# Cross-attention on one core: late stores placed between a tile's transposing DMAs

**Trace summary.** The page is one execution under the profiler, slowest core; times in us unless marked ns, Lnnn a source line. Parts: engine busy times, 40 slices in busy tenths (PEclk is TensorE's granted clock), DMA queues, the critical chain, the costliest instruction groups (busy, mean ns, idle before and its releaser), DMA issues.

```text
span 642.2 us, 10890 instructions
## 1 busy us (share of the span) xinstructions
PE 598.7 (93%) x3498; PEld 523.4 (81%) x3498; DVE 486.0 (76%) x1044; ACT 405.6 (63%) x1082; POOL 408.3 (64%) x467
## 2 busy tenths in 40 slices
PE   8989988879899999999979999999899999999997
PEld 7778867768789897898868988779778887789886
DVE  4758877658778788886877787885778877886884
ACT  3757755547657676665756666665666766775771
POOL 5275641796559665596644956669555976578661
PEclk9999999999989999999989999999999999999999
DMA  6034495655643855557673444245543324433351
GB/s 184 31 53 103 101 178 126 143 142 117 113 103 76 178 114 112 121 125 120 111 132 66 79 113 81 67 66 136 88 89 79 80 79 80 112 67 61 63 63 43
DMA packets 152267, 64.19 MB, mean 100 GB/s; under 512 B 135495, under 2 KB 149523, under 8 KB 152211
## 3 DMA queue, kind: packets, MB, share of 16 engines
q1 hardware_dynamic: 151922, 62.51, 47.4%
q10 hardware_dynamic: 288, 0.98, 0.4%
HBM read 27.15 MB, written 11.93 MB: 61 GB/s over the span
## 4 chain that ended last, share of the span: by engine, by line
PE 45%; DVE 21%; DMA 14%; POOL 9%; SPq 4%; issue 3%; ACT 3%; POOLq 0%; DVEq 0%; ACTq 0%
DMA turned<-joined 11%; DVE mx L1050 7%; PE tbank L801 7%; PE ring L671 5%; PE pv L879 5%; DVE wt_lo L1182 5%; PE pv L880 5%; PE pv L881 5%; PE ring L672 5%; PE ring L673 5%; POOL joined L591 5%; PE ring L890 3%; ACT wt_hi L1017 1%; ACT weights L922 1%; SPq L466 1%
## 5 line engine op out<-in xcount | busy, mean ns | idle before, releaser
L922 ACT ACTIVATE weights<-ring,neg_max 128x512 f32<-128x512 f32 (+1 forms) x309 | 200.5, 661 | 59.8 <-DVE neg_max L1054 56.0
L1050 DVE TENSOR_REDUCE mx<-ring 128x1 f32<-128x512 f32 (+1 forms) x309 | 191.3, 653 | 62.0 <-PE ring L673 61.1
L591 POOL COPY joined<-turned 128x768 uint16<-128x768 uint16 x124 | 126.2, 1058 | 147.2 <-DMA turned<-joined 147.1
L1017 ACT ACTIVATE wt_hi<-tbank 128x512 fp32r<-128x512 f32 (+1 forms) x219 | 126.1, 576 | 147.1 <-PE tbank L801 82.6
L1182 DVE TENSOR_TENSOR wt_lo<-tbank,wt_hi 128x512 fp32r<-128x512 f32 (+3 forms) x219 | 131.7, 613 | 24.8 <-ACT wt_hi L1017 24.4
L801 PE MATMUL tbank<-ident,weights 128*128 128x128 f32 (+1 forms) x803 | 125.8, 273 | 22.6 <-DVE wt_lo L1182 22.2
L801 PEld LDWEIGHTS tbank<-ident,weights 128*128 128x128 f32 (+1 forms) x803 | 94.9, 141 | 61.4 <-issue 39.2
L671 PE MATMUL ring<-ctxT_hi,q_hi 128*128 128x512 f32 (+1 forms) x309 | 134.4, 435 | 3.2 <-DVE xT_lo L1066 2.6
L879 PE MATMUL pv<-wt_hi,ctx_hi 128*128 128x384 f32 (+1 forms) x341 | 125.5, 368 | 6.0 <-POOL wt_lo L599 3.0
L599 POOL TENSOR_TENSOR wt_lo<-joined,wt_hi 128x384 fp32r<-128x384 f32 x124 | 114.4, 945 | 16.5 <-ACT wt_hi L1008 10.5
L583 POOL COPY joined<-weights 128x768 uint16<-128x768 uint16 x124 | 99.8, 831 | 31.2 <-ACT weights L922 27.0
(11 more groups left out here) (133 smaller groups left out, 632.7 us busy)
## 6 DMA issues: line engine op xcount, KB each, us to landing
q_hi<-q_store_hi SPq DMA_DIRECT2D x28, 200.0 KB, 4.2
q_lo<-q_store_lo SPq DMA_DIRECT2D x28, 200.0 KB, 4.2
ctx_in<-in_ctx_dram SPq DMA_DIRECT2D x7, 704.0 KB
recip_rows<-recip_line SPq DMA_DIRECT2D x24, 192.0 KB, 4.2
q_store_hi<-stage SPq DMA_DIRECT2D x16, 200.0 KB, 2.9
q_store_lo<-stage SPq DMA_DIRECT2D x16, 200.0 KB, 3.7
q_store_hi<-stage SPq DMA_DIRECT2D x16, 150.0 KB, 2.7
q_store_lo<-stage SPq DMA_DIRECT2D x16, 150.0 KB, 3.0
```

The source lines that it names most:

```text
L591: pool.tensor_copy(words.rearrange("p (k h) -> p h k", h=2), source[:, :, :].rearrange("p (h s) r -> p h (s r)", h=2)).then_inc(joined_don ...
L922: done = act.activation(weights[:, t % 2, START[c]:START[c] + WIDTH[c]], src[:, 0:WIDTH[c]], ACT.Exp, bias=neg_max[:, t:t + 1], accum_out= ...
L1017: act.activation(wt_hi[g % 2][:, CS * c:CS * c + CS, at:at + r], tbank[k % TBANKS][:, :, 0:r], ACT.Copy).then_inc(wt_hi_done, 1)
L1050: dve.tensor_reduce(mx[:, t, c:c + 1], src[:, 0:WIDTH[c]], AX.X, ALU.max).then_inc(chunk_max, 1)
```

**Starting point.**

- median of 3 runs: 646.07 us (642.11 to 649.9)
- the profiled execution: 644.21 us
- its span: 642.2 us
- TensorE matmul (PE) busy: 598.7 us, 93%
- VectorE (DVE) busy: 486.0 us, 76%
- ScalarE (ACT) busy: 405.6 us, 63%
- GpSimd (POOL) busy: 408.3 us, 64%
- mean granted TensorE clock: 0.992

**Computes.**

```python
# x (8,100,128), ctx (8,1444,128), 16 heads of 64, all float32
qh = (x @ W_qs).reshape(8, 100, 16, 64)
kh = (ctx @ W_ks).reshape(8, 1444, 16, 64)
vh = (ctx @ W_vs).reshape(8, 1444, 16, 64)
attn = softmax(einsum('bqhd,bkhd->bhqk', qh, kh) / 8.0)
out  = einsum('bhqk,bkhd->bqhd', attn, vh).reshape(8, 100, 1024) @ fc_w + fc_b
z = out + x
y = (z - mean(z)) * rsqrt(var(z) + 1e-5) * ln_g + ln_b
```

**Patch.** SP no longer issues a group's reciprocal store, the spread and the late query stores ahead of the next group's first transposing DMA. It issues the transposes of quarters 0 and 1, then the query stores of the step before and the reciprocal store, then quarters 2 and 3, then the spread. The query stores of steps in which no group ends stay where they were, and so does the end of the last batch. The query loads of a step still stand ahead of the transposes of the next one. The context transposes go from steps 5, 7 and 9 to 6, 8 and 10, and the query projections of batches 1 to 3 from steps 6, 8 and 10 to 5, 7 and 9.

```diff
-NEXT_CTX = {5: [("ctxT", 0)], 7: [("ctxT", 1)], 9: [("ctxT", 2)]}
+NEXT_CTX = {6: [("ctxT", 0)], 8: [("ctxT", 1)], 10: [("ctxT", 2)]}
...
-Q_STEPS += [(1, t) for t in (6, 8, 10)] + [(2, t) for t in (0, 1, 2, 3, 6, 8, 10)] + [(3, t) for t in (0, 1, 2, 3, 6, 8)]
+Q_STEPS += [(1, t) for t in (5, 7, 9)] + [(2, t) for t in (0, 1, 2, 3, 5, 7, 9)] + [(3, t) for t in (0, 1, 2, 3, 5, 7)]
...
-            def spread_reciprocals(b, g, first):
+            def store_reciprocals(b, g):
                 n = len(GROUPS[g])
                 sp.wait_ge(recip_ready, b * NG + g + 1)
                 sp.dma_start(recip_line[g, 0:P * n].rearrange("(p t) -> p t", t=n),
                              recip[:, GROUPS[g].start:GROUPS[g].stop]).then_inc(recip_stored, 16)
+
+            def spread_reciprocals(b, g, first):
+                n = len(GROUPS[g])
                 sp.wait_ge(recip_stored, b * 16 * NG + 16 * (g + 1))
...
-            def turn_parts(n):
-                for p in range(PARTS):
-                    sp.wait_ge(halved, n * PARTS + (p + 1))
-                    if n * PARTS + p >= TURNED_BUFS:
-                        sp.wait_ge(joined_done, n * PARTS + p + 1 - TURNED_BUFS)
-                    sp.dma_start_transpose(...).then_inc(turned_done[p], 16)
+            def turn_part(n, p):
+                sp.wait_ge(halved, n * PARTS + (p + 1))
+                if n * PARTS + p >= TURNED_BUFS:
+                    sp.wait_ge(joined_done, n * PARTS + p + 1 - TURNED_BUFS)
+                sp.dma_start_transpose(...).then_inc(turned_done[p], 16)
+
+            def side_stores(kind, t):
+                for what, n in sides(kind, t):
+                    if what == "Q":
+                        store_queries(n)
...
                     if t in by_dma(kind):
-                        turn_parts(dma_tile(b, kind, t))
+                        n = dma_tile(b, kind, t)
+                        bb, gg = (b, g - 1) if g else (b - 1, NG - 1)
+                        turn_part(n, 0)
+                        turn_part(n, 1)
+                        side_stores(*((kind, t - 1) if t else (min(b - 1, LOOP), TILES - 1)))
+                        store_reciprocals(bb, gg)
+                        turn_part(n, 2)
+                        turn_part(n, 3)
+                        spread_reciprocals(bb, gg, bb == 0)
...
-                    if t == GROUPS[group_of(t)].stop - 1:
-                        spread_reciprocals(b, group_of(t), kind == 0)
-                    for what, n in sides(kind, t):
-                        if what == "Q":
-                            store_queries(n)
+                    if t + 1 < TILES and t + 1 not in GROUP_STARTS:
+                        side_stores(kind, t)
+                    elif kind == LAST and t == TILES - 1:
+                        side_stores(kind, t)
+                        store_reciprocals(b, g)
+                        spread_reciprocals(b, g, False)
```

More of the change, by code:

```diff
@@ L486, in _ @@
             CTX_STEP = 3
-            def turn_parts(n):
-                for p in range(PARTS):
-                    sp.wait_ge(halved, n * PARTS + (p + 1))
-                    if n * PARTS + p >= TURNED_BUFS:
-                        sp.wait_ge(joined_done, n * PARTS + p + 1 - TURNED_BUFS)
-                    sp.dma_start_transpose(turned_halves[(n * PARTS + p) % TURNED_BUFS][:, :, :], halves[p])\
-                      .then_inc(turned_done[p], 16)
+            GROUP_STARTS = [group.start for group in GROUPS]
+            def turn_part(n, p):
+                sp.wait_ge(halved, n * PARTS + (p + 1))
+                if n * PARTS + p >= TURNED_BUFS:
+                    sp.wait_ge(joined_done, n * PARTS + p + 1 - TURNED_BUFS)
+                sp.dma_start_transpose(turned_halves[(n * PARTS + p) % TURNED_BUFS][:, :, :], halves[p])\
+                  .then_inc(turned_done[p], 16)
+            def side_stores(kind, t):
+                for what, n in sides(kind, t):
+                    if what == "Q":
+                        store_queries(n)
             def body(b, kind):
                 for t in range(TILES):
+                    g = group_of(t)
                     if t in by_dma(kind):
-                        turn_parts(dma_tile(b, kind, t))
+                        n = dma_tile(b, kind, t)
[7 more added lines that the diff above has]
+                        spread_reciprocals(bb, gg, bb == 0)
                     if t == CTX_STEP and kind != LAST:
```

**Estimate beforehand.** TensorE, busy 93% of the span, was taken to set the pace. About half of its 22.2 us wait would return, the rest being matmul work: 646.1 - 10 = 636 us, 8 in 10 between 626 and 646.

**After the run.** The kernel now needs 4.1% less time.

| | before | after |
|---|---|---|
| median | 644.09 us (4 runs) | 616.03 us (4 runs, 615.4 to 621.2) |
| ratio | | 0.9594, 95% interval 0.9544 to 0.9643 |
| span of the profiled execution | 642.2 us | 614.0 us |
| its time | 644.21 us | 616.01 us |
| mean granted TensorE clock | 0.992 | 0.999 |

On another chip the same pair took 637.01 and 618.35 us, a ratio of 0.9692 (0.9655 to 0.9729). So the gain is 19 to 28 us, depending on the chip. A ratio is taken from the fast runs of both kernels and is not the quotient of the two medians; here the two differ by up to 0.8%.

A forecast was written before the change was run, and what follows sets the result against it.

The forecast's parts named there:

- the turned weights make TensorE's holes: Group boundaries: VectorE stands 39.2 us for POOL's join, TensorE 22.2 us for VectorE's wt_lo; the change acts on these waits.
- About 5 us sooner with query stores: Group boundaries with query stores: the first two transposes should start about 5 us sooner.
- 1.5 to 2.5 us without: Group boundaries without query stores: the first two transposes should start about 1.5 to 2.5 us sooner.
- of TensorE's 22.2 us: TensorE's wait for VectorE's wt_lo: about half of 22.2 us comes back, entered as 10 us off the total.
- the exponentials, the banks and the later halves still bind: Reason only about half of TensorE's 22.2 us returns: ScalarE's exponentials, the banks and the later halves; no separate size.
- the rest of the time is matmul work that stays: TensorE, busy 93% of the span: time outside the recovered wait is matmul work and does not change.
- moving the context transposes only moves work: Context transposes shifted to other steps: work only moves, with no gain entered in the sum.
- the third and fourth transposes stay near their old times: Group boundaries: behind the reciprocal or late query store, they start near their old times; ScalarE needs them three steps on.
- stay ahead: Boundary without query stores: two query loads stand between store and transpose (377.03 to 381.13, 4.1 us) and remain there.
- The way to the other side: Query store's wait holds later halves; low halves late, 0.5 us per boundary, 660 us; slower by over 1%: 0.07.
- the spread, about 7 us later: Reciprocals spread about 7 us later, but are used a group, some 17 us, on.

**Why the prediction had the sign and missed the size.**

The main cause is SP's order: the first two transposing DMAs of a group no longer stand behind stores that wait for something. With the new order alone, the steps left where they were, the kernel took 621.3 us beside 646.3 (ratio 0.9558, 0.9486 to 0.963). VectorE's wait for the joined weights fell from 39.2 to 6.0 us and TensorE's wait for the low halves from 22.2 to 5.2 us. The step shift alone took 653.7 us beside the same 646.3 (1.0057, 1.0009 to 1.0105). The order does not act by one hold alone. With only the reciprocal store and the wait for its landing put back ahead of the first transpose, most of the gain stayed: 621.0 us beside 640.7 (0.9733, 0.9664 to 0.9801).

The prediction said 636 us (626 to 646), a gain of 10. Measured were 616.0 us, a gain of 28 (19 on another chip, 637.0 to 618.4). Point by point:

- That the turned weights make TensorE's holes, and that an earlier start of the first two transposes closes them: right. VectorE's wait for the join is 6.3 us in the changed kernel, and the transposing DMAs fell from 11% to 1% of the chain that ended last.
- "About 5 us sooner with query stores": about right. From the last batch's output mean to the transposes ahead of step 9 of batch 3 it was 25.2 us (297.3 to 322.5) and is 19.3 us (283.6 to 302.9). "1.5 to 2.5 us without": low. At the boundary before step 3 of batch 6, in the loop, the first transpose stood 13.8 us ahead of the mean and now stands 17.5 us, 3.7 us sooner. Counted from the end of POOL's first word split of a tile, the first transpose came on average 4.7 us late at the 15 boundaries of batches 0 to 3 and now comes 0.8 us late; at the other 16 it was 3.1 us and is 0.03 us.
- The step that failed first is the term of the sum "of TensorE's 22.2 us", its wait for VectorE's low halves, "about half comes back". 17.5 us came back (22.2 to 4.7). The reasons given for half, that the exponentials, the banks and the later halves still bind, were not weighed by any row, and nothing of the kind took their place: the loop leaves TensorE 3.9 us idle in 211.6.
- The second is "the rest of the time is matmul work that stays". TensorE's busy time fell by 7.1 us (598.7 to 591.6) with the same 3498 matmuls. A hole of 3.71 us at 328 us was followed by some 6 us at half clock, and one of 2.36 us at 175 us by 0.56 of the clock from 177 to 180 us. The mean granted clock rose from 0.992 to 0.999, which over 642 us is an estimated 4.5 us. The other 2.6 us stay open; 1.2 of them lie in the loop (208.9 to 207.8 us), where both traces have a clock of 1.00. The Trainium skill, TensorE: Matmul & The Clock Gate, Part 1, says that the array's default is the throttled clock and activity releases it. The trace agrees: 0.50 right after the hole, 1.00 again some 6 us later.
- The third, in the traces alone: "moving the context transposes only moves work". With the order alone TensorE still stood up to 2.8 us for the next context in step 5, and the clock was 0.75 from 140 to 144 us; with the steps shifted as well, that wait (2.4 us in the kernel before) is gone. In the time a gain of the shift is not shown: the ratio is 0.9558 with the order alone, and 0.9594 and 0.9692 on two chips with both.
- The waits and the busy time together, from the two traces: 17.5 (low halves by VectorE) + 7.1 (busy) + 2.4 (context) + 1.9 (low halves by POOL, 3.0 to 1.1) - 1.3 (attended, 2.9 to 4.2) = 27.6 of the 28.2 us between the spans.
- That the third and fourth transposes stay near their old times: wrong where it was read. At the boundary in batch 3 the third starts 22.5 us after the mean, 5.4 us sooner than before (27.9) and ahead of the old first one (25.2). With the order alone it is 24.2 us, so most of this is the order and 1.7 us the shift, by which no query is projected in step 8 any more.
- Which hold costs was read as one thing, and it differs by batch. In the loop, which stores no queries, the prediction saw that the query loads "stay ahead" of the transposes and missed that they were themselves held by the reciprocals, and so stood right in front. With the loop's loads issued ahead of the reciprocals in the kernel before, and nothing else changed, an interval took 70.2 us, as short as the changed kernel's 70.5 on the same chip, and the kernel took 633.4 us beside 637.0 (0.9938, 0.9898 to 0.9978). The kernel before had 73.2 us in its one trace, of another run. In the early batches neither store makes the loss alone: with only the query stores ahead the kernel took 623.5 us, with only the reciprocals ahead 629.0, and with both ahead, and the query loads behind them as before, 653.7. Whether the two holds share one slack there, or the place of the query loads makes the rest, no run separates.
- The way to the other side, that the query store's wait holds the later halves until low halves come late for the product: it did not happen. TensorE's wait for POOL's low halves fell from 3.0 to 1.1 us. That the spread, about 7 us later, is still in time for its reader held: VectorE never waited for it. The margin is small. With all stores behind the fourth transpose VectorE waited for the spread three times, up to 3.1 us, and the kernel took 626.4 us beside 640.7 (0.9814, 0.9756 to 0.9873).

What stays open: how the 20.3 us gained up to the mean of batch 3 split between the two stores and the query loads. Single edits differ by 3 to 10 us there, and the changed kernel's own two traces by 3 us (354.5 and 357.5).

**What to carry to other kernels.**

An issuing engine that waits for one thing holds all that stands behind it. So read the timeline of that queue, and ask of each entry what it is held by and what it holds, transfers that are "ahead anyway" included. Where a starved matmul engine stands for microseconds, price the wait and the time at the lower clock beside it. A deferred store has a window of two sides: past the transfer that it would hold, and before its own reader needs it.

**What was not expected of the hardware.**

- The transposes landed faster once nothing bulky was issued right in front of them, with the same data. In the loop the median is 3.6 us before, where the spread (192 KB) and, at three boundaries of four, two query loads (200 KB each) stand in front, 2.9 us with the loads moved away alone, and 2.5 us with the spread gone as well. The query loads themselves landed in 4.4 us and now in 2.4. The Trainium skill, DMA: Bandwidth & Descriptors, Queues, rings and completion order, says that each DMA engine consumes the descriptors of a ring in order; that all of these are issued by SP and land later behind bulk agrees with it.
- A wait can shrink a long way without the time moving. In the loop VectorE's wait for the join is 6.1, 4.7, 1.6 and 0.2 us in four of these kernels, and their three intervals take 211.9, 210.6, 211.6 and 211.6 us. At 15.2 us they took 219.5.
- The length of one wait of TensorE does not tell by itself whether the clock falls. With all stores behind the fourth transpose the clock was 0.50 to 0.57 for 6 us after a stand of 2.67 us, and in the kernel before it was 0.56 for 3 us after one of 2.36 us. In the second trace of the changed kernel a stand of 2.95 us at 100 us had no fall behind it.
